# Contiguous query rows, later rank matmuls, and another order at the boundary between attention and experts

### What is the reference?

```python
# x [16, 128, 256], ctx [16, 128, 64]; 32 query heads, 8 key/value heads, head size 8
def attn(q, k, v):                       # k = v = ctx
    qh = q.reshape(b, s, 8, 4, 8).transpose(0, 2, 3, 1, 4)
    kh = k.reshape(b, s, 8, 8).transpose(0, 2, 1, 3)
    vh = v.reshape(b, s, 8, 8).transpose(0, 2, 1, 3)
    w = softmax(einsum('bkgsd,bktd->bkgst', qh, kh) / sqrt(8))
    return einsum('bkgst,bktd->bkgsd', w, vh).transpose(0, 3, 1, 2, 4).reshape(b, s, 256)
x = x + attn(layernorm(x), ctx, ctx)
h = layernorm(x).reshape(2048, 256)
probs = softmax(h @ router_w.T)          # 32 experts
rw, sel = top_k(probs, 4); rw = rw / sum(rw)
for e in range(32):                      # hidden size 96
    y_e = (silu(h @ gate[e].T) * (h @ up[e].T)) @ down[e].T
    out += where(sel == e, rw, 0).sum(-1) * y_e
x = x + out
```

### What was edited?

The host passes a second copy of x with its columns ordered by head group; each batch's query rows are loaded from it into `xn` by a DMA and normalised in place, and `qrow` is laid out so that a transpose reads contiguous columns. The rank matmuls and the placing of a batch stand one step later in the turn. The raw matmuls of the down weights are gone: ScalarE and VectorE split them from SBUF, all of the low parts within the first 32 pages. Filler matmuls (`keep_busy`) are put in the last turns, and there are 28 in place of 8 behind them. The page table's last five steps and the weighing stand after the first pages' first turns, and its matmul after page 1. Scatters of a batch are spread over two turns.

```diff
 UNROLL = 4
 RING = 8
 WEIGHT_STEPS = 8
-DOWN_PARTS, DOWN_BANKS = 16, 4
-DOWN_AT = {(B, 6): range(0, 2), (B + 1, 2): range(2, 4)}
-DOWN_HIGH_AT = {(B, 7): range(0, 2), (B + 1, 6): range(2, 4)}
-DOWN_DONE = 2 * (DOWN_PARTS - DOWN_BANKS)
+DOWN_PARTS = 16
+DOWN_HIGH_AT = {(B, 7): range(0, 3), (B + 1, 2): range(3, 4)}
+BUSY_AT = {(B, 3): 3, (B, 4): 2, (B, 6): 2, (B + 1, 0): 3, (B + 1, 4): 2, (B + 1, 6): 3}
+TABLE_FIRST = 13
 NORMS_AT = {0: 2, UNROLL - 1: 3}
 RESULTS_FROM = FIRST_PAGES + RING + TOP_K
 SUMS_FROM = FIRST_PAGES + 2 * RING
 LAG = 4
-BUSY_FIRST, BUSY_EXPERTS = 16, 8
+BUSY_FIRST, BUSY_EXPERTS = 16, 28
 
 
...
-        qrow = sb("qrow", [P, UNROLL, KVH, 4, D, G], F32R)
+        qrow = sb("qrow", [P, UNROLL, NQ, G, QUAD, 4, D], F32R)
...
@@ -213,9 +213,9 @@
         pos = sb("pos", [P, UNROLL, TOP_K], U32)
         hist = sb("hist", [1, B + 1, E])
 
-        spread = probs[:, :, :].rearrange("p h n -> p (h n)")[:, 0:6 * (B + 1) * E].rearrange("p (m b e) -> p m b e", m=6, e=E)
-        bounds = spread[:, 0, :, :]
-        taken, reach, number, left, junk = (spread[:, m, 0:B, :] for m in range(1, 6))
+        krest = krows[:, :, :, :].rearrange("p b q t -> p (b q t)")[:, RING * ROW:RING * ROW + 3 * B * E]
...
                 sp.dma_start(x2[:, c * UNROLL:(c + 1) * UNROLL, :], xv[:, c * UNROLL:(c + 1) * UNROLL, :]).then_inc(x_in[c], 16)
 
+            def load_query_rows(b):
+
+                if not b.first:
+                    sp.wait_ge(query_p.sem, query_p.at("low", b.plus(-UNROLL)))
+                alone(sp)
+                sp.dma_start(xn[:, b.slot, :], x_by_group[b.one(), :, :].rearrange("o s h -> (o s) h")).then_inc(xq_in[b.slot], 16)
+
             def diagonal(b):
...
+            load_query_rows(Idx(0, 0))
             sp.dma_start(cst[:, :], const).then_inc(const_in, 16)
             sp.dma_start(rt[:, :, :], router_t).then_inc(router_in, 16)
             load_x(1)
+            load_query_rows(Idx(0, 1))
             sp.dma_start(ctx[:, :, :], ctx_rows.rearrange("b t c -> t b c")).then_inc(ctx_in, 16)
             load_keys(1)
             sp.wait_ge(zeroed_v, 1)
             diagonal(Idx(0, 0))
+            load_query_rows(Idx(0, 2))
             load_x(2)
             diagonal(Idx(0, 1))
+            load_query_rows(Idx(0, 3))
             load_keys(2)
             diagonal(Idx(0, 2))
             load_x(3)
             diagonal(Idx(0, 3))
             load_keys(3)
             sp.wait_ge(const_in, 16)
-            for n in range(0, E, RING):
-                blank(n, RING)
-
-            def diagonal_and_weights(b):
+            for k in range(UNROLL):
+                load_query_rows(Idx(0, UNROLL + k))
+                blank(k * RING, RING)
+
+            def prepare(b):
+                load_query_rows(b.plus(UNROLL))
+                diagonal(b)
+
+            def prepare_and_load(b):
+                prepare(b)
+                load_weights(b)
+
+            def prepare_last(b):
                 diagonal(b)
                 load_weights(b)
-            steps_of(sp, UNROLL, B - WEIGHT_STEPS, diagonal)
-            steps_of(sp, B - WEIGHT_STEPS, B, diagonal_and_weights)
+            steps_of(sp, UNROLL, B - WEIGHT_STEPS, prepare)
+            steps_of(sp, B - WEIGHT_STEPS, B - UNROLL, prepare_and_load)
+            steps_of(sp, B - UNROLL, B, prepare_last)
 
 
...
-                    src = qrow[:, b.slot, q * QUAD:(q + 1) * QUAD, :, :, g].rearrange("p j n d -> p (j n d)")
+                    src = qrow[:, b.slot, q, g, :, :, :].rearrange("p j n d -> p (j n d)")
                     last = nc.tensor.transpose(qt_ps[q][:, g * S:(g + 1) * S].bitcast(F32R), src, identr[:, :])
...
 
-            def down_weights_raw(k):
-
-                if k == 0:
-                    pe.wait_ge(max_taken, KVH * B)
-                    pe.wait_ge(exp_taken, KVH * B)
-                    pe.wait_ge(weights_in, 16 * (CH + 1) * WEIGHT_STEPS)
-                es = down_part(k)
-                nc.tensor.matmul(down_ps[k], ident[0:I, 0:I], dw[:, es, :].rearrange("p e n -> p (e n)"),
-                                 start=True, stop=True).then_inc(down_raw, 1)
-
             def keep_busy(n, to):
 
                 for _ in range(n):
@@ -589,9 +600,9 @@
                     if u == 0:
                         do(transpose_sums, b.plus(-1), 0)
                         do(sum_values, b.plus(-1), 1)
-                        do(route_rank, b.plus(-3))
                     if u == 1:
                         do(queries_for_exp, b, 1)
+                        do(route_rank, b.plus(-3))
                     if u == 3:
...
                         keep_busy(1, pv_ps)
-                    for k in DOWN_AT.get((b.k, u), ()):
-                        down_weights_raw(k)
+                    if (b.k, u) in BUSY_AT:
+                        if (b.k, u) == (B, 3):
+                            pe.wait_ge(max_taken, KVH * B)
+                        keep_busy(BUSY_AT[(b.k, u)], max_ps[0])
 
             pe.wait_ge(zeroed_v, 5)
             keep_busy(BUSY_FIRST, pv_ps)
@@ -619,9 +632,7 @@
             pe.wait_ge(sums_copied, NQ * B)
             nc.tensor.matmul(ps[:, 6, :], ones[0:1, :], hist[0:1, 1:B + 1, :].rearrange("p b e -> p (b e)"),
                              start=True, stop=True).then_inc(hist_t, 1)
-            pe.wait_ge(own_v.sem, own_v.at("diag1", zero))
-            nc.tensor.matmul(table_ps, ones, diagonals, start=True, stop=True).then_inc(own_t, 1)
-            keep_busy(BUSY_EXPERTS, qt_ps[0])
+            keep_busy(BUSY_EXPERTS, max_ps[0])
 
 
...
@@ -665,7 +676,7 @@
                 pe.wait_ge(hidt_high, t.times(1, 1))
                 if not (t.first and t.k < 2):
                     pe.wait_ge(y_copied, t.times(1, -1))
-                if isinstance(t.p, int) and t.k == 0:
+                if t.first and t.k == 0:
                     pe.wait_ge(own_v.sem, own_v.at("limit", zero))
...
                 expert_turn(Idx(0, k, RING))
+                if k == 1:
+                    pe.wait_ge(own_v.sem, own_v.at("diag1", zero))
+                    nc.tensor.matmul(table_ps, ones, diagonals, start=True, stop=True).then_inc(own_t, 1)
...
                 es = down_part(k)
-                raw = down_ps[k].rearrange("p (e n) -> p e n", n=H) if k < DOWN_BANKS else dw[:, es, :]
-                nc.vector.tensor_tensor(dwlow[:, es, :], raw, dwhigh[:, es, :].bitcast(F32), ALU.subtract).then_inc(down_low, 1)
+                nc.vector.tensor_tensor(dwlow[:, es, :], dw[:, es, :], dwhigh[:, es, :].bitcast(F32), ALU.subtract).then_inc(down_low, 1)
 
             def places(b, name):
...
                         do(norm2, b2, "sq")
-                        do(places, b3, "at")
                     if u == 1:
                         do(norm2, b2, "corr")
                         do(reciprocals, b1, 0)
                         do(norm2, b2, "rstd")
-                        do(places, b3, "pos")
                         do(divide, b1, 0)
                         do(norm2, b2, "shift")
-                        if b.k == B + 1:
-                            down_weights_low(0)
-                            down_weights_low(1)
+                        do(places, b3, "at")
+                    if u == 2:
+                        do(places, b3, "pos")
                     if u == 4:
                         do(reciprocals, b1, 1)
                         do(divide, b1, 1)
@@ -886,9 +897,9 @@
                     if u == 6:
                         do(norm2, b1, "stats")
                         do(norm2, b1, "aggr")
+                        do(norm2, b1, "ve")
                     if u == 7:
                         do(choose, b2, "idx")
-                        do(norm2, b1, "ve")
                         do(choose, b2, "hot")
...
+                if name == "fixed":
+                    nc.vector.memset(limit[:, 0:FIRST_PAGES], 0.0)
+                    op = nc.vector.tensor_copy(owner[:, 0:FIRST_PAGES], iota)
...
-                    op = nc.vector.scalar_tensor_tensor(number, taken, 1.0 / P, reach, ALU.mult, ALU.mult)
...
                 if name == "owner":
                     w("start")
                     nc.vector.tensor_scalar(rowsi[:, :], begin[:, :], 0.0, None, ALU.max)
-                    nc.vector.tensor_copy(owner[:, 0:FIRST_PAGES], iota)
                     op = nc.vector.tensor_copy(owner[:, FIRST_PAGES:PAGES], owneri[:, :])
                 if name == "limit":
-                    nc.vector.memset(limit[:, 0:FIRST_PAGES], 0.0)
                     op = nc.vector.tensor_scalar(limit[:, FIRST_PAGES:PAGES], limit[:, FIRST_PAGES:PAGES], -OUTSIDE,
                                                  cst[:, C_COVERED:C_COVERED + 1], ALU.mult, ALU.add)
                 op.then_inc(inc, 1)
-            down_weights_low(2)
-            down_weights_low(3)
-            for name in own_v.names:
-                own(name)
-
-
             dve.wait_ge(tops_kept, 2 * B)
```

(133 more changed lines are left out.)

1 line of the change is left out of this document (removed).

### What does the profiler show before the change?

How to read it: one execution, slowest core, us unless ns; L and a number is a source line. 1 busy time by engine, 2 the same in 40 slices (tenths; PEclk the granted TensorE clock), 3 DMA queues, 4 the chain that set the end, 5 groups by cost and what they waited for, 6 DMA issues and landing times.

```text
span 381.9 us, 10140 instructions
## 1 busy us (share of the span) xinstructions
PE 330.4 (87%) x2082; PEld 256.6 (67%) x2083; DVE 274.4 (72%) x1050; ACT 264.7 (69%) x737; POOL 213.7 (56%) x269
## 2 busy tenths in 40 slices
PE   0698999499999999999998639999999999999960
PEld 0475666277666677666543228999999988899850
DVE  6479898467888877877735387776665787887774
ACT  1358888388998888887763436777777766677740
POOL 2424222656565656565555532787777666776670
PEclk9989999889999999999986559999999999999985
DMA  8679400216655555541111144666776878887654
GB/s 243 161 196 345 127 9 14 71 59 182 194 178 175 157 182 161 163 169 58 57 58 58 62 131 114 193 195 180 204 207 204 275 231 276 257 242 225 159 145 157
DMA packets 43907, 61.82 MB, mean 162 GB/s; under 512 B 9427, under 2 KB 34398, under 8 KB 43872
## 3 DMA queue, kind: packets, MB, share of 16 engines
q1 hardware_dynamic: 36240, 44.37, 40.6%
q0 software_dynamic: 7632, 17.07, 12.6%
HBM read 35.83 MB, written 27.53 MB: 166 GB/s over the span
## 4 chain that ended last, share of the span: by engine, by line
PE 66%; issue 11%; DVE 9%; POOL 6%; DMA 3%; ACT 3%; SPq 1%; POOLq 0%; DVEq 0%; ACTq 0%
PE ps L655 16%; PE ps L511 7%; PE ps L486 5%; PE ps L649 5%; PE ps L521 5%; PE ps L534 5%; PE ps L676 4%; PE ps L673 3%; PE ps L661 3%; PE ps L674 3%; POOL slots L1239 3%; PE ps L543 2%; PE ps L577 2%; DMA cst<-const 2%; PE ps L558 2%
## 5 line engine op out<-in xcount | busy, mean ns | idle before, releaser
L1285 POOL DMA_INDIRECT results<-probs,dest x95 | 99.5, 1048 | 49.8 <-issue 25.6
L757 DVE TENSOR_REDUCE qrow<-ps 128x4 fp32r<-128x512 f32 x128 | 86.5, 685 | 18.7 <-PE ps L511 18.0
L1239 POOL DMA_INDIRECT slots<-slotrow,pos x64 | 64.2, 1003 | 50.0 <-ACT slotrow L1113 26.9
L1087 ACT ACTIVATE probs<-ps 128x512 f32<-128x512 f32 x128 | 74.8, 598 | 21.5 <-PE ps L521 20.9
L655 PE MATMUL ps<-guw,probs 128*128 (+1 forms) x380 | 77.5, 327 | 0.3 <-ACT probs L1187 0.3
L511 PE MATMUL ps<-scoring 128*128 128x512 f32 x128 | 60.4, 471 | 1.8 <-DVE qrow L757 1.1
L655 PEld LDWEIGHTS ps<-guw,probs 128*128 128x128 f32 x380 | 59.4, 190 | 0.5 <-ACT probs L1187 0.5
L521 PE MATMUL ps<-scoring 128*128 128x512 f32 x128 | 52.4, 412 | 0.0
L486 PEld LDWEIGHTS ps<-identr,qrow 128*128 128x128 f32 x256 | 42.8, 202 | 10.9 <-issue 6.9
L1006 DVE TENSOR_TENSOR probs<-probs,ps 128x96 f32<-128x96 f32 x95 | 24.1, 254 | 33.1 <-ACT probs L1171 30.4
L486 PE MATMUL ps<-identr,qrow 128*128 128x128 f32 x256 | 42.4, 292 | 4.5 <-POOL qrow L1220 3.5
(11 more groups left out here) (123 smaller groups left out, 616.6 us busy)
## 6 DMA issues: line engine op xcount, KB each, us to landing
krows<-slots SPq DMA_DIRECT2D x95, 132.0 KB
qrow<-results SPq DMA_DIRECT2D x15, 512.0 KB, 4.4
guw<-gate_up SPq DMA_DIRECT2D x16, 384.0 KB
slots<-cst SPq DMA_DIRECT2D x4, 1056.0 KB, 11.3
dw<-down SPq DMA_DIRECT2D x8, 384.0 KB
krows<-ctx_k SPq DMA_DIRECT2D x4, 512.0 KB, 4.7
x<-x_in_dram SPq DMA_DIRECT2D x4, 512.0 KB, 5.1
scoring<-krows SPq DMA_DIRECT2D x64, 32.0 KB, 1.9
```

The costliest lines, as they stand in the source:

```text
L757: nc.vector.reduce_max(qrow[:, b.slot, q * QUAD:(q + 1) * QUAD, 3, 0, g], max_ps[u % 2].rearrange("p (j t) -> p j t", t=S), AX).then_inc(m ...
L1087: nc.scalar.activation(probs[:, h, :], exp_ps[h % 2], ACT.Exp, scale=SCALE).then_inc(exp_taken, 1)
L1239: nc.gpsimd.indirect_dma_start(slots, bass.IndirectOffsetOnAxis(pos[:, b.slot, k:k + 1], 0), slotrow[:, b.slot, :], None).then_inc(scatter ...
L1285: nc.gpsimd.indirect_dma_start(results, bass.IndirectOffsetOnAxis(dest[:, t.slot:t.slot + 1], 0), yout[:, t.slot, :], None, bounds_check=N ...
```

### How fast was the old version?

| what | value |
|---|---|
| median of 3 runs | 383.32 us |
| the profiled execution's own time | 383.76 us |
| its span | 381.9 us |
| TensorE (PE) busy | 330.4 us, 87% |
| VectorE (DVE) busy | 274.4 us, 72% |
| ScalarE (ACT) busy | 264.7 us, 69% |
| GpSimd (POOL) busy | 213.7 us, 56% |
| chain by engine | PE 66%, issue 11%, DVE 9%, POOL 6%, DMA 3%, ACT 3% |

### What did the forecast say?

The prediction took TensorE to bound the steady attention turns and saw the gain at the stage boundary: 383.3 - 7 (boundary) + 0.6 (query loads) = 376.9 us, range 372.5 to 381.5.

### What happened to the run time?

Faster: a run takes 4.3% less time than it did.

The kernel after takes 367.90 us (median of 4 runs, 365.84 to 368.11) against 383.59 us before (4 runs, 383.24 to 384.77): ratio 0.957, interval 0.953 to 0.961. That is 15.7 us faster, where 6.4 us were forecast. The profiled execution spans 365.9 us, 16.0 us less than before.

What follows compares the result with a forecast made beforehand.

Steps and rivals of the forecast that it cites:

- Nothing from the rows, within 0.1 us a turn.: Steady attention turns: contiguous query rows only shorten work of ScalarE, which has room; no gain, within 0.1 us a turn.
- TensorE busy 40.00 of 40.00 us as proof of the only limit.: Steady attention turns, 100 to 140 us: TensorE is the limit, with VectorE busy 31.31 and ScalarE 35.62 us.
- The rank matmuls' move worth nothing.: Steady attention turns: rank matmuls keep their cost and only stand elsewhere; no gain, within 0.1 us a turn.
- Last logits 4 us earlier through the removed raw matmuls.: Stage boundary: without raw down-weight copies of 3.52 and 3.66 us, last logits 4.5 us earlier, less filler 4 us.
- The first page 5.5 to 9 us earlier, 2 us given back.: Expert stage starts 5.5 us earlier at half clock, up to 9 at full; table's tail and weighing return 2 us.
- From batch 11 to the end, 7 us of gain.: Stage boundary and expert stage: gain of 7 us taken with the clock in between; steady pages stay the same.
- 0.6 us for query loads at the start.: Start of the kernel: extra query loads stand ahead of the constants, whose landing heads the chain; plus 0.6 us.
- The side on which the time was to end slower: Opening: blanks and later query rows in one queue stretch it 8 us; boundary gains 5.5; 386 us; slower 0.08.

### Why was the prediction wrong: a second limit that the full TensorE hid?

Main cause of the measured outcome: two parts of the change, the contiguous query rows and GpSimd's new order of scatters, work together. In a steady turn of the attention stage each removes a different limit: the rows shorten TensorE's stream, and the new order shortens a loop through the programs of four engines, so that a turn fell from 10.33 to 9.58 us. The new order also brings the first residual adds and the last four batches forward. The kernel before with just these two parts took 371.0 us against 384.1, 13.1 us where the whole change gave 15.7; its trace has 5.3 us in nine steady turns, 4.2 ahead of them, of which two scatters fewer ahead of an add explain 2.5, and 4.5 in the last four batches. The rows alone gave 2.2 us, and the whole change with GpSimd's old order put back took 386.6 us, slower than no change.

Point by point:

- **"Nothing from the rows, within 0.1 us a turn."** This is the step that failed. The rows were read as a saving for ScalarE (its normalisation went from 860 to 601 ns), which had room. They also changed what TensorE loads: a transpose's source had been read with a step of four floats, and its weight load took 202 ns; contiguous, it takes 146. A turn has four groups of four transposes, and in the chain they went from 2.00 us (0.47, 0.56, 0.47 and 0.50) to 1.22 us (0.29, 0.30, 0.29 and 0.34); the turn shrank by 0.75 us (10.33 to 9.58). The Trainium skill, Advanced Engine Details and Errata, section SBUF Cachelines, says that SBUF has cachelines of 16 bytes and that a different line at each access costs a penalty. The two loads agree: the old source had 16 bytes from element to element.
- **TensorE busy 40.00 of 40.00 us as proof of the only limit.** Wrong as well. With the rows alone the turn stayed at 10.16 us and TensorE idled 1.74 us in 40. A loop of almost the same length stood beside it: residual add, second norm, top four, rank and score matmuls, the keeping of the choice, three scatters at about 1.0 us each with 0.3 between, next add, 10.22 us round. The prediction put no price on the move of two of those scatters behind the add. With it and the rows the turn is 9.74 us, with the whole change but the old rows 10.29, and with the rows alone 10.16: neither part by itself takes off more than 0.2 us.
- **The rank matmuls' move worth nothing.** Too low: put back, the kernel took 370.7 us, and the turn 9.75 in place of 9.58. With the rest of the change in and GpSimd's old order put back the turn is 10.85 us, against 10.16 with the rows alone: in that chain the scatters wait for the placing, which stands later. That the move is harmful there is read from the chain, not from a run with the move alone.
- **Last logits 4 us earlier through the removed raw matmuls.** Right in kind and mis-sized: taken out alone they moved the last logits 3.3 us and the time 2.4. Yet the last four batches gained 8.5 us in the whole change (36.87 to 28.33). They too wait on the scatters: the rows alone took them to 35.74 us, and the new order on top of the rows to 32.40. With the 3.3 us of the raw matmuls these steps add up to 7.8 of the 8.5 us.
- **The first page 5.5 to 9 us earlier, 2 us given back.** Counted from batch 11's logits it came 10.6 us earlier, 8.5 of them ahead of the last logits and only 2.1 behind. The page waited for the last scatters (to 206.91 us) and the loads behind them, not for the fillers, which ended at 209.50 and took 298 ns each and not 386 (8.33 us for 28). The table was almost ready by then, so starting pages inside it bought nothing. The price of 2 us was near: the seventh page started 10.85 us after the first in place of 8.67, which is 2.2 us; the other 1.5 us of the stage's 3.7 come later and were not traced. With the table and the weighing put whole before the first page the kernel took 363.3 us. The seventh page then started 8.63 us after the first, which is 2.2 us of the 4.5 between the two traces; 1.9 lie in the opening, where the programs are the same.
- **From batch 11 to the end, 7 us of gain.** The sum is 6.9 us (8.5 + 2.1 - 3.7), so the boundary's net size was met, by luck: its terms differ from those predicted, and the 7 us do not follow from the prediction's own terms. Midway between 5.5 and 9 us is 7.2, and less the 2 us given back 5.2, which would have made 378.7 us. The surplus is all ahead of it: 2.3 us to batch 2 and 6.8 in the nine steady turns.
- **0.6 us for query loads at the start.** The constants landed at 8.55 us in place of 8.23. The side on which the time was to end slower, the blanks and query rows stretching the opening, did not come: batch 2's logits were earlier, 80.74 against 83.06, since only one scatter stands ahead of the residual add, which starts at 68.71 in place of 71.00. With the whole change but GpSimd's old order they come at 82.94. The wait in the chain ahead of it (5.54 us before, 6.75 after) is not for the blanks: GpSimd waits there for VectorE's variances (ve) of the last batches' first norm, at 65 us:

```profile
65.21 1.02 POOL L1223 TENSOR_TENSOR seed<-ve,neghalf 128x4 f32<-128x4 f32 x1 [6.79 <-DVE ve L745]
```

- **The fillers in the last turns.** They raised the granted clock from 0.58 to 0.73 of full speed in 190 to 200 us, both means between TensorE's two levels of 1.2 and 2.4 GHz, and moved nothing: without them the kernel took 366.9 us.

### What carries over to other kernels?

A fully busy TensorE is not proof that it is the one limit: follow the loop from an operation of one turn to the same operation of the next through every engine's program order, and compare its length with the turn; where both are equal, a change to either shows little until the other is shortened. Ask of a changed layout what it does to every reader, weight loads too, and of work moved across a stage boundary whether the engine that does it was waiting anyway before the boundary (then leave it there) and is on the path behind it.

### What did the runs show of the hardware?

- A TensorE weight load of 128x128 fp32r values took 202 ns with 16 bytes from element to element and 145 to 148 ns when contiguous, and the matmul of the transpose behind it 289 against 241 ns in the records from 100 to 140 us.
- An indirect scatter of 128 rows held GpSimd for 0.96 to 1.05 us in the steady turns, with 0.30 us of issue between two, so one such instruction more ahead of a needed operation moves it by about 1.3 us: from the start of the first scatter to the residual add were 3.78 us with three ahead of it and 1.26 with one.
- The opening of this kernel differs between executions of like programs: batch 2's logits came at 78.8 to 81.8 us in the traces with the new scatter order, and at 82.9 to 85.1 in those with the old one. With the rows alone and with rows and new order, two programs that are alike up to the first scatter, GpSimd's last operation on the first norm started at 66.88 and 64.35 us.
